# A graph kernel's strip and weight blocks laid out tile by tile, with a third buffer of one-hots

## The chip, the cores and the metric

The kernel runs on one core of one Trainium2 chip, written by hand in Bass: each engine (TensorE, called PE here; VectorE, DVE; ScalarE, ACT; GpSimd, POOL; SyncE, SP) has its own program, and they meet at semaphores. The metric is device time in microseconds, from three runs; beside it stands one profiled execution with its trace.

## The reference, cut to what matters

Four graph layers on 3125 nodes of 96 features and 103125 directed edges sorted by their end `dst` (every node has its loop). After each layer comes a residual sum and a layer norm.

```python
x = layernorm(x + gcn0(x))        # sums over edges, no weights: in and out degrees, x @ W + b
x = layernorm(x + gcn3(x))        # three convolutions: dis[src] * w * dis[dst], each relu'd but the last
x = layernorm(x + resnorm(x))     # two convolutions without weights, graph norm, relu, residuals
x = layernorm(x + attention(x))   # per edge: q[dst] * k[src] * e, 8 heads, exp, sums over dst

def gcn_conv(x, src, dst, w, W, b):               # one of gcn3's three
    dis = rsqrt(segment_sum(w, dst))              # with loops of weight 1
    norm = dis[src] * w * dis[dst]
    return segment_sum((x @ W)[src] * norm[:, None], dst) + b
```

So a layer is a product of a 3125 x 3125 matrix with the features: the matrix counts edges in the first and third layer, and holds sums of edge weights in the second.

## The kernel before, in words

Nodes are cut into 25 tiles (`NT`) of 125 lanes (`LANES`). A node's tile is `hi`, its place in the tile `lo`. The kernel has four stages.

**`examine_edges`** loads the edge list, checks that it is sorted and close-packed, and works out numbers that later stages use as addresses: `ring_col` (the first column of a quad in the ring) and `in_reach` (the place of an edge group within its quad), both times `NT`.

**`add_edges`** (the edge stage) builds both matrices. Edges come in groups of 128, one per partition; eight groups are a batch `g` (`G = 8`, 101 batches), four are a quad `q` (202 quads). For a batch DVE writes one-hot rows: `hot_lo` (the lane of `src`, and the same row times three bf16 parts of the weight), `hot` (200 columns: the tile of `src` and one of 8 places of `dst`) and `hot_hi`. PE multiplies them into a PSUM bank `ps_four[q % 3]` of 2 x 500 columns, a table of counts and one of weights: 25 tiles for each of 20 nodes (`REACH`). A matmul of a group (L748, L754) writes 200 neighbouring columns from the place that `in_reach` names; two matmuls of zeros (L744) clear the rest. ACT copies the bank, but for its first node, to the `strip` in SBUF (L666), DVE adds the first node's column (L830), and the bank is free. The strip is a ring of 4 x 125 nodes; its layout is node outside, tile inside, `strip[:, table, node * NT + tile]`. When a block of 125 nodes `b` is full, DVE adds the loops (L835), SP stores the weights to `w_blocks[b]` (L610), ACT converts the counts to bf16 tile by tile in five pieces (L682: `by_tile` reads every 25th value) and SP stores them (L612). The engines run rounds `r` of four batches; block `b` is finished in the first batch of round `b + 2` and converted in its second to fourth; ACT begins round `r` with a wait for the store of block `r - 3`. One-hots have two buffers: DVE writes batch `g + 1` only when PE is through with batch `g - 1`.

```python
if g > 0:
    dve.wait_ge(multiplied, 2 * g)      # body(): before the lanes of batch g + 1
lanes(g + 1, s)
```

**`graph_layers`** runs six passes of 25 jobs (one per block): pass 0, 4 and 5 with counts in bf16, passes 1 to 3 with weights in f32. SP loads a block's table ahead (L1056, L1061: four buffers each). A weighted job is 25 f32 matmuls into `acc[j % 2]` (L1298; the trace shows two instructions for each), whose moving operand is one tile of the table with nodes 25 values apart:

```python
nc.tensor.matmul(acc[j % 2][0:D, 0:L], g[(k - 1) % 2][0:L, t, :], w_tab[s][0:L, :, t], ...)
```

ACT copies the sum (L1190), PE multiplies it by the layer's weights within the next job, at its tile 6 (L1278), DVE finishes the block (L1469 on); in the third weighted pass DVE also normalises it to `x` (L1457), which PE turns at tile 21 of that next job (L1287). The next pass needs these rows in its first job. Each engine's order is written out by hand.

**`attention_windowed`** then gathers rows per edge with POOL's indirect DMAs (L2376); the change leaves it alone.

The functions that the change touches:

Of the kernel before, what the change touches and what calls it, by code (L numbers as in the profile page):

```python
# [16 lines left out]
F32 = mybir.dt.float32  # L17
BF16 = mybir.dt.bfloat16
I32 = mybir.dt.int32
# [31 lines left out]
LANES = N // NT  # L51
SLOTS_B = 4
# [467 lines left out]
def add_edges(nc, key, dst_f, ring_col, in_reach, parts, hi_f, strip, x_lanes, ident, ci, x, w_blocks, c_blocks, last_stored,  # L520
# [6 lines left out]
    with ctx:  # L527
        mem = Phase(nc, ctx, "add_edges")
        counts = mem.sb("counts", [P, NT, P], BF16)
        hot_lo = [mem.sb(f"hot_lo{s}", [P, 4, G, P], BF16) for s in range(2)]  # L530
        hot = [mem.sb(f"hot{s}", [P, G, PLACES], BF16) for s in range(2)]
        hot_hi = [mem.sb(f"hot_hi{s}", [P, G, NT + 1], BF16) for s in range(2)]
# [4 lines left out]
        piece = mem.sb("piece", [P, ET], BF16)  # L537
        high2 = parts[:, 3, :].bitcast(BF16).rearrange("p (e two) -> p e two", two=2)
        middle2 = parts[:, 1, :].bitcast(BF16).rearrange("p (e two) -> p e two", two=2)
        iota_i = mem.sb("iota_i", [P, PLACES], I32)  # L540
# [4 lines left out]
        noughts = mem.sb("noughts", [1, NT * REACH], BF16)  # L545
# [35 lines left out]
        HEAD, OVERLAP = slice(0, REACH * NT), slice(RING * NT, (RING + REACH) * NT)  # L581
# [11 lines left out]
        def slot(q):  # L593
            return slice((q % SLOTS_B) * LANES * NT, (q % SLOTS_B + 1) * LANES * NT)

        def by_tile(b, n):

            first = (b % SLOTS_B * LANES + n * PIECE) * NT
            return strip[:, 0, first:first + PIECE * NT].rearrange("p (c t) -> p t c", t=NT)

        def last_part(n):

            return last_counts[:, :, n * PIECE:(n + 1) * PIECE], by_tile(NT - 1, n)
# [20 lines left out]
        def _(pool):  # L624
# [3 lines left out]
            nc.gpsimd.memset(strip[:, :, OVERLAP], 0.0).then_inc(ends_clear, 1)  # L628
            for b in range(0, NT - 2, SLOTS_B):
                pool.wait_ge(folded, b // SLOTS_B + 1)  # L630
                nc.gpsimd.memset(strip[:, :, OVERLAP], 0.0).then_inc(overlap_clear, 1)
                pool.wait_ge(head_converted, b + 1)
                pool.wait_ge(weights_stored[0], 16 * (b // SLOTS_B + 1))
                nc.gpsimd.memset(strip[:, :, HEAD], 0.0).then_inc(ends_clear, 1)
# [4 lines left out]
        def _(act):  # L639
# [14 lines left out]
            def columns(first, end):  # L654

                why = "a node number less RING times the multiples of RING up to it, times the number of tiles"
                _, at = nc.values_load_multi_w_load_instructions(ring_col[0:1, first:end], engines=(mybir.EngineType.Activation,),
                                                                 min_val=0, max_val=(RING - 1) * NT, skip_runtime_bounds_check_because=why)
                ats.update(zip(range(first, end), at))

            def copy(q):
# [4 lines left out]
                nc.scalar.activation(strip[:, :, bass.ds(ats.pop(q) + NT, (REACH - 1) * NT)], ps_four[q % BANKS][:, :, NT:REACH * NT],  # L666
                                     ACT.Copy).then_inc(copied, 1)

            def scaled(g):

                act.wait_ge(lo_ready, g + 1)
                for j in range(BY_ACT, G):
                    done = nc.scalar.activation(hot_lo[g % 2][:, 1, j, :], hot_lo[g % 2][:, 0, j, :], ACT.Copy, scale=parts[:, 0, g * G + j:g * G + j + 1])
                done.then_inc(parts_ready, 1)

            def convert(b, n):
# [5 lines left out]
                done = nc.scalar.activation(counts[:, :, n * PIECE:(n + 1) * PIECE], by_tile(b, n), ACT.Copy)  # L682
# [37 lines left out]
        def _(pe):  # L720
            pe.wait_ge(noughts_ready, 2)
            for k in range(54):
                nc.tensor.matmul(ps_four[k % 2][:, 0, 0:NT * REACH], nought[:], noughts[:], start=True, stop=True)

            def spots(g):

                why = "the first node of the place of a tile in the reach of its four, cut off at its end, times the number of tiles"
                _, at = nc.values_load_multi_w_load_instructions(in_reach[0:1, G * g:G * g + G], engines=(mybir.EngineType.PE,), min_val=0,
                                                                 max_val=(REACH - WINDOW) * NT, skip_runtime_bounds_check_because=why)
                return at  # L730

            def batch(g):

                s, at = g % 2, spots(g)
                for u in range(2):
# [6 lines left out]
                    both = ps_four[q % BANKS]  # L742
# [2285 lines left out]
```

## Time and profile before

| | us |
|---|---|
| median of three runs (2813.59 to 2816.76) | 2816.56 |
| profiled execution, own time | 2817.09 |
| its span, first to last instruction | 2815.1 |

Busy time in the span: PE 2373.0 us (84%), its weight loads (PEld) 1987.3, DVE 1234.0, ACT 1012.7, POOL 820.9. Busy PE includes time in which matmuls are slow or wait inside the array, since their ends are modelled. The granted clock is that of PE: 1.00 is 2.4 GHz, 0.50 is 1.2 GHz; its mean is 0.796. In rows of the order of time, an entry gives its start, its length and a count of merged instructions; two successive starts on PE tell what an instruction really costs there.

### The profile page before, as it was taken

How to read it: one execution, taken by the hardware profiler on the slowest of the kernel's cores; microseconds unless marked ns; L12 is line 12 of the kernel's file. 1: busy time of each engine (PE TensorE's matmuls, PEld its weight loads, DVE VectorE, ACT ScalarE, POOL GpSimd, SP SyncE). 2: the span in 40 equal slices, each digit the busy share in tenths (PEclk: the TensorE clock that was granted, in tenths of full speed). 3: DMA queues.
4: the chain of work that ended last, by engine and by line, in shares of the span. 5: the costliest groups of instructions: out<-in, count | busy, mean ns of one | idle time of the engine just before them, and what ended most of it. 6: DMA issues, size and time to landing. Idle time of an engine off the chain costs nothing. (4 is left out here: it accounts for less than half of the span.)

```text
span 2815.1 us, 44309 instructions
## 1 busy us (share of the span) xinstructions
PE 2373.0 (84%) x14784; PEld 1987.3 (71%) x14784; DVE 1234.0 (44%) x3469; ACT 1012.7 (36%) x2088; POOL 820.9 (29%) x860
## 2 busy tenths in 40 slices
PE   7888888699999999999999896677777777777775
PEld 4666666478888888888887784666776776677665
DVE  6877778561000000012222324555555555555554
ACT  4999999731000000000001213334343444344342
POOL 0000000100000000000000001677777777777775
PEclk9999999899999999999999996555555555555555
DMA  1332323584333333333343571755555555555552
GB/s 47 128 130 118 135 117 127 182 279 164 137 137 137 137 140 140 142 142 139 138 166 118 177 242 59 196 156 162 161 161 157 164 164 156 161 161 160 154 162 73
DMA packets 149136, 417.12 MB, mean 148 GB/s; under 512 B 50818, under 2 KB 70296, under 8 KB 136088
## 3 DMA queue, kind: packets, MB, share of 16 engines
q1 hardware_dynamic: 110126, 334.76, 34.9%
q0 software_dynamic: 38784, 79.48, 10.9%
q8 instruction: 125, 2.05, 0.3%
q14 instruction: 101, 0.83, 0.1%
HBM read 347.71 MB, written 66.43 MB: 147 GB/s over the span
## 5 line engine op out<-in xcount | busy, mean ns | idle before, releaser
L1298 PE MATMUL graph_layers_acc<-graph_layers_w_tab,graph_layers_g 125*96 125x125 f32 x3750 | 868.0, 406 | 0.0
L2376 POOL DMA_INDIRECT attention_windowed_vkv<-kv_dram,ttention_windowed_vsrc x808 | 783.7, 970 | 247.0 <-issue 225.6
L1298 PEld LDWEIGHTS graph_layers_acc<-graph_layers_w_tab,graph_layers_g 125*96 125x96 f32 x3750 | 672.3, 181 | 163.2
L2467 PE MATMUL attention_windowed_vps_e<-attention_windowed_vwe,attention_windowed_vattr 97*128 97x96 f32 x1616 | 403.7, 431 | 111.6 <-DVE ttention_windowed_vscore L2542 85.0
L2481 PE MATMUL attention_windowed_vps_s<-attention_windowed_hot,attention_windowed_vmsg 128*104 128x32 f32 x1616 | 319.8, 362 | 184.6 <-DVE attention_windowed_vmsg L2546 161.5
L2481 PEld LDWEIGHTS attention_windowed_vps_s<-attention_windowed_hot,attention_windowed_vmsg 128*104 128x104 f32 x1616 | 297.4, 289 | 215.9 <-DVE attention_windowed_vmsg L2546 187.3
L2467 PEld LDWEIGHTS attention_windowed_vps_e<-attention_windowed_vwe,attention_windowed_vattr 97*128 97x128 f32 x1616 | 366.1, 331 | 118.2 <-issue 118.1
L1469 DVE SCALAR_TENSOR_TENSOR graph_layers_z<-graph_layers_prod,graph_layers_dis,graph_layers_b 125x96 f32<-125x96 f32 x75 | 23.8, 318 | 746.4 <-PE graph_layers_prod L1278 746.4
L1128 POOL CAST graph_layers_g<-graph_layers_w_tab 125x480 bf16<-125x480 f32 x4 | 2.3, 583 | 1186.3 <-ACT graph_layers_w_tab L1175 1179.5
L754 PE MATMUL add_edges_ps_four<-add_edges_hot,add_edges_hot_lo 128*128 128x200 bf16 x2424 | 315.5, 251 | 0.0
L2409 ACT ACTIVATE attention_windowed_vmsg<-ttention_windowed_vscore 128x32 f32<-128x32 f32 x202 | 46.3, 229 | 596.9 <-DVE ttention_windowed_vscore L2542 596.9
L1190 ACT COPY graph_layers_aggT<-graph_layers_acc 96x125 f32<-96x125 f32 x75 | 19.6, 261 | 595.9 <-PE graph_layers_acc L1298 595.9
L2536 DVE TENSOR_TENSOR attention_windowed_vprod<-attention_windowed_vkv,attention_windowed_vps_q 128x384 f32<-128x384 f32 x202 | 111.5, 552 | 263.1 <-DMA attention_windowed_vkv<-kv_dram,ttention_windowed_vsrc 259.0
L748 PE MATMUL add_edges_ps_four<-add_edges_hot,add_edges_hot_lo 128*128 128x200 bf16 x808 | 206.3, 255 | 0.0
L666 ACT ACTIVATE strip<-add_edges_ps_four 128x950 f32 x202 | 192.5, 953 | 27.6 <-PE add_edges_ps_four L754 23.4
L1310 PE MATMUL graph_layers_acc<-graph_layers_g,graph_layers_c_tab 125*128 125x288 bf16 (+1 forms) x1400 | 194.3, 288 | 0.7 <-DVE graph_layers_g L1484 0.7
L754 PEld LDWEIGHTS add_edges_ps_four<-add_edges_hot,add_edges_hot_lo 128*128 128x128 bf16 x2424 | 172.1, 98 | 0.9
L682 ACT ACTIVATE add_edges_counts<-strip 128x625 bf16<-128x625 f32 x120 | 163.8, 1406 | 6.7 <-DVE strip L835 6.7
L1310 PEld LDWEIGHTS graph_layers_acc<-graph_layers_g,graph_layers_c_tab 125*128 125x128 bf16 x1400 | 137.7, 99 | 34.7 <-DVE graph_layers_g L1484 1.0
L744 PE MATMUL add_edges_ps_four<-add_edges_noughts,add_edges_nought 1*128 1x300 bf16 x404 | 86.7, 294 | 78.8 <-DVE add_edges_hot L795 56.2
L2404 ACT ACTIVATE attention_windowed_hot_T<-attention_windowed_far,attention_windowed_one 96x512 bf16<-96x512 f32 x202 | 145.8, 722 | 6.5
L2400 ACT ACTIVATE attention_windowed_far<-attention_windowed_vdrow,minus_node 96x512 f32<-96x512 f32 x202 | 142.6, 706 | 10.8 <-DMA ttention_windowed_q_rows<-q_dram 10.8
(246 smaller groups left out, 2577.6 us busy)
## 6 DMA issues: line engine op xcount, KB each, us to landing
graph_layers_w_tab<-w_blocks SPq DMA_DIRECT2D x75, 1562.5 KB
graph_layers_c_tab<-c_blocks SPq DMA_DIRECT2D x56, 800.0 KB
attention_windowed_vattr<-in_attr_T SPq DMA_DIRECT2D x202, 192.0 KB, 2.7
attention_windowed_vdrow<-dstf_dram SPq DMA_DIRECT2D x202, 192.0 KB, 3.2
w_blocks<-strip SPq DMA_DIRECT2D x24, 1562.5 KB, 5.3
c_blocks<-add_edges_counts SPq DMA_DIRECT2D x24, 800.0 KB, 3.3
first_table<-c_blocks SPq DMA_DIRECT2D x19, 800.0 KB, 4.8
attention_windowed_vkv<-kv_dram,ttention_windowed_vsrc POOLq DMA_INDIRECT x808
```

The costliest lines, as they stand in the source:

```text
L666: nc.scalar.activation(strip[:, :, bass.ds(ats.pop(q) + NT, (REACH - 1) * NT)], ps_four[q % BANKS][:, :, NT:REACH * NT], ACT.Copy).then_in ...
L682: done = nc.scalar.activation(counts[:, :, n * PIECE:(n + 1) * PIECE], by_tile(b, n), ACT.Copy)
L748: nc.tensor.matmul(cells[:, 0], hot_lo[s][:, 0, e, :], hot[s][:, e, :], start=False, stop=m == Q4 - 1)
L754: last = nc.tensor.matmul(cells[:, 1], hot_lo[s][:, 1 + part, e, :], hot[s][:, e, :], start=False, stop=m == Q4 - 1 and part == 2)
L1298: return nc.tensor.matmul(acc[j % 2][0:D, 0:L], g[(k - 1) % 2][0:L, t, :], w_tab[s][0:L, :, t], start=t == 0, stop=t == NT - 1)
L1310: return nc.tensor.matmul(acc[j % 2][:, 0:width], c_tab[s][0:L, t, :], g3[0:L, t, 0:width], start=t == 0, stop=t == NT - 1)
L2376: nc.gpsimd.indirect_dma_start(out=kv[s][:, k, :], out_offset=None, in_=kv_dram, in_offset=bass.IndirectOffsetOnAxis(ap=src4[s][:, k:k + 1 ...
L2400: nc.scalar.activation(far[s % 2][:], drow[:, s, :], ACT.Abs, bias=minus_node[0:Q_LANES, bass.ds(q, 1)]).then_inc(far_ready, 1)
L2404: nc.scalar.activation(hot_T[s][:].rearrange("p k e -> p (k e)"), far[s % 2][:], ACT.Relu, scale=-1.0, bias=one[0:Q_LANES]).then_inc(hot_T ...
L2467: nc.tensor.matmul(ps_e[s % BANKS][:, k, :], attr[:, s, k * P:(k + 1) * P], wes[:], start=True, stop=True)
L2481: last = nc.tensor.matmul(ps_s[s % 2], msg[s][:, k, :], hot[s][:, k, :], start=k == 0, stop=k == Q4 - 1)
L2536: nc.vector.tensor_tensor(prod[:], kv[s][:, :, 0:D], ps_q[s % BANKS][:], ALU.mult)
```

## The change

The strip turns from node-outside to tile-outside: `strip[:, table, tile, PAD + node]`, with `PAD = 3` columns ahead of the ring; the 128 columns of a block end with its 125 nodes. PSUM banks, `ring_col`, `in_reach` and the columns of `hot` follow: a quad's bank is 25 tiles of 20 nodes, and a group's matmul writes 25 runs of 8. A block of weights is stored as 25 runs of 128 columns per partition and loaded as such, so `w_blocks` and `w_tab` grow from 3125 to 3200 columns, and the weighted matmul reads 125 neighbouring values. One-hots get a third buffer (`HOTS = 3`); `third2` takes the place of the dead `key`, and `iota_i` and `piece` lie in the third `hot` until it is first written. The zeros for PE are cut to 300 columns, so the warm-up is 80 matmuls of 300 columns in place of 54 of 500. The core of the diff:

```diff
+PAD = P - LANES
...
+        HOTS = 3
+        hot_lo = [mem.sb(f"hot_lo{s}", [P, 4, G, P], BF16) for s in range(HOTS)]
...
-        third2 = mem.sb("third2", [P, ET, 2], BF16)
+        third2 = key[:].bitcast(BF16).rearrange("p (e two) -> p e two", two=2)
...
+        spare = hot[HOTS - 1][:].rearrange("p g n -> p (g n)")
+        iota_i = spare[:, 0:2 * PLACES].bitcast(I32)
+        piece = spare[:, 2 * PLACES:2 * PLACES + ET]
...
-        noughts = mem.sb("noughts", [1, NT * REACH], BF16)
+        noughts = mem.sb("noughts", [1, NT * (REACH - WINDOW)], BF16)
...
         def slot(q):
-            return slice((q % SLOTS_B) * LANES * NT, (q % SLOTS_B + 1) * LANES * NT)
+            return slice(PAD + (q % SLOTS_B) * LANES, PAD + (q % SLOTS_B + 1) * LANES)
-        def by_tile(b, n):
-            first = (b % SLOTS_B * LANES + n * PIECE) * NT
-            return strip[:, 0, first:first + PIECE * NT].rearrange("p (c t) -> p t c", t=NT)
+        def by_piece(b, n):
+            first = PAD + b % SLOTS_B * LANES + n * PIECE
+            return strip[:, 0, :, first:first + PIECE]
+        def by_node(banks):
+            return banks[:, :, 0:NT * REACH].rearrange("p c (t n) -> p c t n", n=REACH)
...
-                sp.dma_start(w_blocks[b], strip[:, 1, slot(b)]).then_inc(weights_stored[b % SLOTS_B], 16)
+                sp.dma_start(w_blocks[b].rearrange("p (t c) -> p t c", c=P), strip[:, 1, :, slot(b).stop - P:slot(b).stop]).then_inc(weights_stored[b % SLOTS_B], 16)
...
-            nc.gpsimd.memset(strip[:, :, OVERLAP], 0.0).then_inc(ends_clear, 1)
+            nc.gpsimd.memset(strip[:, :, :, OVERLAP], 0.0).then_inc(ends_clear, 1)
...
-                nc.scalar.activation(strip[:, :, bass.ds(ats.pop(q) + NT, (REACH - 1) * NT)], ps_four[q % BANKS][:, :, NT:REACH * NT],
+                nc.scalar.activation(strip[:, :, :, bass.ds(ats.pop(q) + 1, REACH - 1)], by_node(ps_four[q % BANKS])[:, :, :, 1:REACH],
...
-                done = nc.scalar.activation(counts[:, :, n * PIECE:(n + 1) * PIECE], by_tile(b, n), ACT.Copy)
+                done = nc.scalar.activation(counts[:, :, n * PIECE:(n + 1) * PIECE], by_piece(b, n), ACT.Copy)
...
-            for k in range(54):
-                nc.tensor.matmul(ps_four[k % 2][:, 0, 0:NT * REACH], nought[:], noughts[:], start=True, stop=True)
+            for k in range(80):
+                nc.tensor.matmul(ps_four[k % 2][:, 0, 0:NT * (REACH - WINDOW)], nought[:], noughts[:], start=True, stop=True)
...
-                    both = ps_four[q % BANKS]
+                    both = by_node(ps_four[q % BANKS])
                     for table in range(2):
-                        nc.tensor.matmul(both[:, table, PLACES:NT * REACH], nought[:], noughts[:, PLACES:], start=True, stop=False)
+                        nc.tensor.matmul(both[:, table, :, WINDOW:REACH], nought[:], noughts[:], start=True, stop=False)
                     for m in range(Q4):
                         e = Q4 * u + m
-                        cells = both[:, :, 0:PLACES] if m == 0 else both[:, :, bass.ds(at[e], PLACES)]
+                        cells = both[:, :, :, 0:WINDOW] if m == 0 else both[:, :, :, bass.ds(at[e], WINDOW)]
...
-                cells = strip[:, :, bass.ds(ats.pop(q), NT)]
-                nc.vector.tensor_tensor(cells, cells, ps_four[q % BANKS][:, :, 0:NT], ALU.add).then_inc(column_added, 1)
+                cells = strip[:, :, :, bass.ds(ats.pop(q), 1)]
+                nc.vector.tensor_tensor(cells, cells, by_node(ps_four[q % BANKS])[:, :, :, 0:1], ALU.add).then_inc(column_added, 1)
...
-                loop = strip[0:LANES, 1, slot(b)].rearrange("p (c t) -> p c t", t=NT)[:, :, b]
+                loop = strip[0:LANES, 1, b, slot(b)]
...
                     if more:
-                        if g > 0:
-                            dve.wait_ge(multiplied, 2 * g)
+                        if g + 1 >= HOTS:
+                            dve.wait_ge(multiplied, 2 * (g + 2 - HOTS))
                         lanes(g + 1, s)
...
-        w_tab = [mem.sb(f"w_tab{s}", [P, LANES, NT]) for s in range(W_SLOTS)]
+        w_tab = [mem.sb(f"w_tab{s}", [P, NT, P]) for s in range(W_SLOTS)]
...
-                    return nc.tensor.matmul(acc[j % 2][0:D, 0:L], g[(k - 1) % 2][0:L, t, :], w_tab[s][0:L, :, t], start=t == 0, stop=t == NT - 1)
+                    return nc.tensor.matmul(acc[j % 2][0:D, 0:L], g[(k - 1) % 2][0:L, t, :], w_tab[s][0:L, t, PAD:P], start=t == 0, stop=t == NT - 1)
...
-                nc.vector.reduce_sum(wsum[:, some], wrow[:, some, :], axis=AX.X).then_inc(wsum_ready, 1)
+                nc.vector.reduce_sum(wsum[:, some], wrow[:, :, some].rearrange("b t c -> b c t"), axis=AX.X).then_inc(wsum_ready, 1)
...
-            nc.scalar.activation(in_reach[:], reach[0:1], ACT.Copy, scale=float(NT))
+            nc.scalar.activation(in_reach[:], reach[0:1], ACT.Copy)
...
-    w_blocks = dram("w_blocks", [NT, P, NT * LANES])
+    w_blocks = dram("w_blocks", [NT, P, NT * P])
...
-        strip = until_added.enter_context(nc.sbuf_tensor("strip", [P, 2, (RING + REACH) * NT], F32))
+        strip = until_added.enter_context(nc.sbuf_tensor("strip", [P, 2, NT, PAD + RING + REACH], F32))
```

## Rows read from the trace of the kernel before

**Rows 1.** Busy us by stretch: PE, PEld, DVE, ACT, POOL; granted clock; DMA share; GB/s
```profile
120.00:220.00 100.00, 82.33 (x917) 63.55 (x915) 78.29 (x193) 94.34 (x150) 1.86 (x2) 1.00 0.30 123
...
545.00:640.00 95.00, 92.02 (x710) 72.05 (x711) 60.50 (x271) 32.77 (x120) 1.74 (x3) 0.95 0.82 283
...
620.00:640.00 20.00, 19.29 (x147) 15.29 (x146) 12.31 (x60) 9.29 (x36) 0.00 (x0) 1.00 0.94 371
...
640.00:929.00 289.00, 289.00 (x1301) 232.92 (x1300) 15.80 (x55) 10.04 (x38) 0.00 (x0) 1.00 0.39 137
...
1760.00:2815.00 1055.00, 757.65 (x4065) 718.30 (x4065) 591.94 (x1618) 412.07 (x906) 783.84 (x809) 0.50 0.57 157
```

**Rows 2.** line L1298: duration ns min/median/max, first and last start
```profile
L1298 PEld LDWEIGHTS graph_layers_acc<-graph_layers_w_tab,graph_layers_g x3750: 161/182/187, 637.3 to 1507.1; 125*96 125x96 f32 x198
L1298 PE MATMUL graph_layers_acc<-graph_layers_w_tab,graph_layers_g x3750: 384/406/424, 637.5 to 1507.4; 125*96 125x125 f32 x198
```

**Rows 3.** order of time, 1100 to 1130 us, PE: start us, us, instruction
```profile
1103.44 0.37 PE L1278 MATMUL graph_layers_prod<-graph_layers_w,graph_layers_aggT 96*125 96x96 f32 x2
...
1114.97 0.37 PE L1278 MATMUL graph_layers_prod<-graph_layers_w,graph_layers_aggT 96*125 96x96 f32 x2
```

**Rows 4.** order of time, PE, 1630 to 1650 us
```profile
1643.18 0.38 PE L1275 MATMUL graph_layers_prod<-graph_layers_aggT,graph_layers_w 96*96 96x125 f32 x2
...
1643.40 2.27 PE L1310 MATMUL graph_layers_acc<-graph_layers_g,graph_layers_c_tab 125*128 125x288 bf16 x17
...
1646.60 0.38 PE L1275 MATMUL graph_layers_prod<-graph_layers_aggT,graph_layers_w 96*96 96x125 f32 x2
...
1646.81 1.15 PE L1310 MATMUL graph_layers_acc<-graph_layers_g,graph_layers_c_tab 125*128 125x288 bf16 x8
```

**Rows 5.** order of time, 1400 to 1412 us, third weighted pass
```profile
1405.72 0.37 PE L1278 MATMUL graph_layers_prod<-graph_layers_w,graph_layers_aggT 96*125 96x96 f32 x2
...
1408.03 0.33 DVE L1457 TENSOR_SCALAR x<-graph_layers_y,graph_layers_mv,graph_layers_sd 125x96 f32<-125x96 f32 x1
```

**Rows 6.** groups of instructions: count, busy us, mean ns, idle before
```profile
L1190 ACT COPY graph_layers_aggT<-graph_layers_acc 96x125 f32<-96x125 f32 x75 | 19.6, 261 | 595.9 <-PE graph_layers_acc L1298 595.9
```

**Rows 7.** line L610, stores of weight blocks: first and last issue, landing
```profile
L610 SPq DMA_DIRECT2D w_blocks<-strip x24: 319/319/343, 73.3 to 522.2; - x24
...
DMA to landing us min/median/max: 5.2/5.3/6.1
```

**Rows 8.** groups of instructions, ACT in the edge stage and before
```profile
L682 ACT ACTIVATE add_edges_counts<-strip 128x625 bf16<-128x625 f32 x120 | 163.8, 1406 | 6.7 <-DVE strip L835 6.7
...
L666 ACT ACTIVATE strip<-add_edges_ps_four 128x950 f32 x202 | 192.5, 953 | 27.6 <-PE add_edges_ps_four L754 23.4 <-ACT strip L666 4.3
...
L643 ACT ACTIVATE add_edges_piece<-parts 128x808 bf16<-128x808 f32 x1 | 0.9, 876 | 1.0 <-DVE parts L764 1.0
...
L2100 ACT ACTIVATE first_node<-dst_i 1x202 int32<-1x202 int32 x1 | 0.6, 573 | 1.3 <-DMA dst_i<-in_dst_cols 1.3
```

**Rows 9.** groups of instructions, DVE, strided and not
```profile
L835 DVE TENSOR_TENSOR strip<-strip,ident 125x125 f32<-125x125 f32 x25 | 10.2, 407 | 0.9
...
L1474 DVE TENSOR_TENSOR graph_layers_y<-graph_layers_z,x 125x96 f32<-125x96 f32 x25 | 6.5, 258 | 2.3
```

**Rows 10.** order of time, PE, 40 to 80 us: two starts of a quad
```profile
49.75 0.42 PE L744 MATMUL add_edges_ps_four<-add_edges_noughts,add_edges_nought 1*128 1x300 bf16 x2
...
69.15 0.42 PE L744 MATMUL add_edges_ps_four<-add_edges_noughts,add_edges_nought 1*128 1x300 bf16 x2
```

**Rows 11.** busy us by stretch, while tables of attention are stored
```profile
1730.00:1740.00 10.00, 5.60 (x18) 3.71 (x17) 6.23 (x27) 4.49 (x14) 4.72 (x7) 0.75 0.35 104
```

**Rows 12.** groups of instructions, warm-up on PE
```profile
L723 PE MATMUL add_edges_ps_four<-add_edges_noughts,add_edges_nought 1*128 1x500 bf16 x54 | 22.7, 617 | 3.8 <-POOL add_edges_noughts L627 3.8
```

**Rows 13.** order of time, weight loads of PE, 1630 to 1650 us
```profile
1646.47 0.28 PEld L1275 LDWEIGHTS graph_layers_prod<-graph_layers_aggT,graph_layers_w 96*96 96x96 f32 x2
1646.71 0.95 PEld L1310 LDWEIGHTS graph_layers_acc<-graph_layers_g,graph_layers_c_tab 125*128 125x128 bf16 x8
```

More of the change, by code:

```diff
@@ L654, in columns @@
             def columns(first, end):
-                why = "a node number less RING times the multiples of RING up to it, times the number of tiles"
+                why = "a node number less RING times the multiples of RING up to it, plus PAD"
                 _, at = nc.values_load_multi_w_load_instructions(ring_col[0:1, first:end], engines=(mybir.EngineType.Activation,),
-                                                                 min_val=0, max_val=(RING - 1) * NT, skip_runtime_bounds_check_because=why)
+                                                                 min_val=0, max_val=PAD + RING - 1, skip_runtime_bounds_check_because=why)
                 ats.update(zip(range(first, end), at))
@@ L721, in _ @@
             pe.wait_ge(noughts_ready, 2)
-            for k in range(54):
-                nc.tensor.matmul(ps_four[k % 2][:, 0, 0:NT * REACH], nought[:], noughts[:], start=True, stop=True)
+            for k in range(80):
+                nc.tensor.matmul(ps_four[k % 2][:, 0, 0:NT * (REACH - WINDOW)], nought[:], noughts[:], start=True, stop=True)
             def spots(g):
-                why = "the first node of the place of a tile in the reach of its four, cut off at its end, times the number of tiles"
+                why = "the first node of the place of a tile in the reach of its four, cut off at its end"
                 _, at = nc.values_load_multi_w_load_instructions(in_reach[0:1, G * g:G * g + G], engines=(mybir.EngineType.PE,), min_val=0,
-                                                                 max_val=(REACH - WINDOW) * NT, skip_runtime_bounds_check_because=why)
+                                                                 max_val=REACH - WINDOW, skip_runtime_bounds_check_because=why)
                 return at
             def batch(g):
-                s, at = g % 2, spots(g)
+                s, at = g % HOTS, spots(g)
                 for u in range(2):
@@ L764, in _ @@
             nc.vector.tensor_tensor(parts[:, 2, :], parts[:, 2, :], high2[:, :, 0], ALU.subtract).then_inc(rest_ready, 1)
-            for s in range(2):
+            for s in range(HOTS):
                 nc.vector.memset(hot_lo[s][:, 0, :, LANES + 1:P], 0.0)
@@ L768, in _ @@
             dve.drain()
-            for s in range(2):
+            for s in range(HOTS):
                 nc.vector.memset(hot_lo[s][:, 0, :, LANES + 1:LANES + 2], 1.0)
@@ L817, in columns @@
             def columns(first, end):
-                why = "a node number less RING times the multiples of RING up to it, times the number of tiles"
+                why = "a node number less RING times the multiples of RING up to it, plus PAD"
                 _, at = nc.values_load_multi_w_load_instructions(ring_col[0:1, first:end], engines=(mybir.EngineType.DVE,),
-                                                                 min_val=0, max_val=(RING - 1) * NT, skip_runtime_bounds_check_because=why)
+                                                                 min_val=0, max_val=PAD + RING - 1, skip_runtime_bounds_check_because=why)
                 ats.update(zip(range(first, end), at))
@@ L2152, in _ @@
             nc.vector.tensor_scalar(turn[:], by_four(dst_f[0:1])[:, :, 0], 1.0 / RING, -0.499, ALU.mult, ALU.add)
-            nc.vector.tensor_scalar(start[:], by_four(dst_f[0:1])[:, :, 0], float(NT), None, ALU.mult)
+            nc.vector.tensor_scalar(start[:], by_four(dst_f[0:1])[:, :, 0], float(PAD), None, ALU.add)
             dve.wait_ge(block_f_ready, 1)
@@ L2161, in _ @@
             dve.drain()
-            nc.vector.scalar_tensor_tensor(ring_col[:], turn[:], -float(RING * NT), start[:], ALU.mult, ALU.add)
+            nc.vector.scalar_tensor_tensor(ring_col[:], turn[:], -float(RING), start[:], ALU.mult, ALU.add)
             dve.wait_ge(off_block_ready, 1)
```

46 lines of the change are left out of this document (22 added, 24 removed).

## The prediction

> **What bounds the kernel now.** I read the busy time by stretch first, then single lines, then the order of single instructions. The kernel falls into four stages. In the edge stage, for which the stretch from 120 to 220 us stands, ACT is busy 94 us, PE 82, DVE 78 [rows 1]. In the first graph pass (545 to 640 us) the DMA carries 283 GB/s and PE is nearly full [rows 1]. In the three weighted passes PE is busy for all of the 289 us from 640 on while the granted clock is 1.00 (2.4 GHz) and DVE and ACT together need 26 [rows 1]. From 1760 us the attention runs to the end at a granted clock of 0.50 (1.2 GHz), with POOL busy 784 of 1055 us [rows 1]; the change touches no instruction there. So two stages can move: the weighted passes, where PE alone sets the time, and the edge stage, where ACT is the fullest engine.
>
> **The weighted passes.** They hold 3750 matmul instructions of L1298 (75 jobs, 25 tiles, two instructions for an f32 matmul), from 637.5 to 1507.4 us: 870 us [rows 2]. One job runs from one L1278 to the next, 11.53 us [rows 3]; two instructions of L1278 take 0.21 of it, so one of L1298 takes (11.53 - 0.21)/50 = 226 ns. Its moving operand is `w_tab[0:L, :, t]`: 125 f32 values, 100 bytes apart. The same trace has an f32 matmul of the same width over neighbouring values: L1275, 125 moving columns, 96 stationary ones, same clock. Its two instructions start 0.22 and 0.21 us before the next matmul [rows 4], so 107.5 ns each, less than half. After the change the operand is `w_tab[0:L, t, 3:128]`, neighbouring values. I take 107.5 ns: 3750 x (226 - 107.5) = 444 us less. The bounds are 105 and 115 ns (the step of 0.01 us in these starts, and a stream of 50 that may flow worse than a pair): 454 to 416 us.
>
> What could be late next in a job of 50 x 0.1075 + 0.21 = 5.6 us? The tables: 128 x 25 x 128 x 4 bytes = 1.64 MB per job asks 293 GB/s. The trace shows 371 GB/s at a DMA share of 0.94 and 283 at 0.82 [rows 1], which is 345 to 395 at a full share, so the loads (four slots, three jobs ahead) fit, at about 85%. If 283 were all they get, a job takes 5.8 us and 15 us come back. The chain behind a product in the third pass: L1278 starts at 1405.72, `x` is written at 1408.36 [rows 5], 2.6 us, and is wanted at matmul 21, fifteen tiles (3.2 us) after the product; it fits. So does the product at tile 6, 1.3 us into the job, behind a copy of 0.26 us [rows 6].
>
> **The edge stage.** A round is four batches, eight quads of edge groups, and one block. The first and the last of 24 stores of weights are issued at 73.3 and 522.2 us [rows 7]: 23 rounds of 19.5 us. ACT's 94.3% of it are 18.4 us. Five conversions of 625 values at 1406 ns belong to it [rows 8]; they read f32 100 bytes apart. L666 moves 950 neighbouring values in 953 ns, L643 808 in 876; L2100 reads 202 values 16 bytes apart in 573. So apart costs ACT about twice, and a conversion of 625 in runs of 25 should fall to about 720 ns: 5 x 0.69 = 3.4 us, leaving ACT 15.0 us. The eight copies of a round now write runs of 19; no row has that shape. They could cost nothing more, or, at L682's 2.25 ns for each value, 1.2 us more each; a run of 19 is nearest to L666, so I add 0.05 us each, and ACT stands at 15.4.
>
> DVE's 78.3% are 15.3 us. Its add of one column (L830) goes from runs of 25 to single values. A strided add of 125 values takes 407 ns, one of 96 neighbouring ones 258 [rows 9], which is 0.9 ns more per value; 50 values make 0.05 us, eight of them 0.4. L835 loses its stride, 0.1 less. DVE: 15.6 us. If a single value cost three times that, 0.7 us more.
>
> PE: before conversions begin, ten quads run from 49.75 to 69.15 us (the first and the eleventh start [rows 10]), 1.94 each, 15.5 a round. So three engines need 15.4 to 15.6. They wait for each other in order (PE for one-hots, ACT for PE, DVE for ACT's copy, PE for DVE's column); today the fullest one reaches 94%, and a third buffer lets DVE start a batch's lanes without waiting for PE's last. I take 96%: 16.2 us, and 24 x (19.5 - 16.2) = 79 us less. Without effect of the third buffer it is 16.6 and 70 us. Bounds: 15.5 us (96 less), and 19.5 (nothing).
>
> Stores: a block is now 3200 runs of 512 bytes. The transfer lands after 5.3 us today [rows 7]. Between 1730 and 1740 us stores of 768 and 576 byte runs move 104 GB/s at a share of 0.35 [rows 11], 297 at a full one: 5.5 us for 1.64 MB, some 8 us to landing. A block is finished in the first batch of a round and ACT waits for its store before the next round, three batches or 12 us on; SP's store of counts follows only after the conversions. So both are covered; at twice the price (11 us and 2.5 to landing) the cover is gone and a round gains about 2 us, 48 in all.
>
> Warm-up: 54 matmuls of 500 columns take 22.7 us [rows 12] on PE ahead of the first quad. 80 of 300 at the same 0.84 ns per column are 20.2: 2.5 less. The third pair of memsets, the tables that share memory (their last readers run before the first batch of the third buffer), POOL's memsets in runs of 20, `reduce_sum` over strided rows (8 x 0.5 us, at worst twice) and the register scales lie beside PE work: nothing.
>
> **Sum** against the profiled execution's own 2817.1 us (span 2815.1; the median of the timed runs is 0.5 lower, which changes nothing): 2817.1 - 444 - 79 - 2.5 = 2292 us.
>
> **Rivals.** First, writes to PSUM in runs. A matmul of the edge stage wrote 200 neighbouring columns; now it writes 25 runs of 8, twenty columns apart. No row shows such a write. On the read side a stride costs 226 - 107.5 = 119 ns for 125 columns [rows 3, 4], 0.95 per column. One break per run would make 24 ns on each of 18 matmuls of a quad (16 of 200 columns, two noughts of 12-column runs): 0.43 us, a quad of 2.37, a round of 19.0, and the edge stage gives only 12 us: 2359 us. The Trainium skill (Advanced Engine Details and Errata, PSUM Cachelines) says that any non-contiguous pattern slows matmuls significantly, and also that every two neighbours should be contiguous for best throughput. By its first half this rival holds, by its second half the forecast, since runs of 8 keep their pairs; no run here shows it. Where every column pays 0.95, a matmul gains 190 ns, a quad takes 5.36, a round 42.9, and the stage is 561 us longer: 2817 - 444 - 2.5 + 561 = 2932 us, slower than before. It decides from about 157 ns per matmul on (a round of 38.1 us). Against it: a column costs that on the read side only where no neighbour follows, and seven of eight columns keep theirs.
>
> Second, the weight loads hold PE. L1298's LDWEIGHTS last 182 ns [rows 2]; if they ran one after the other, the passes could not go below 3750 x 0.182 + 19 = 702 us: 168 less, 2568 us. The Trainium skill (Perfetto Trace Analysis, Identifying the Most-Contended Engine) takes the share of LDWEIGHTS as the measure of how near PE is to its limit, and by it 78% would leave little. Against it: two loads of L1275 lie within 0.28 us and the next begins 0.24 us after the first [rows 13], so loads overlap.
>
> Third, the edge stage gains nothing because another wait takes the conversions' place (DVE behind copies, or the store): 2371 us.
>
> **How the numbers follow.** Forecast 2292 (own range 2255 to 2335): 0.70. Edge stage halved or void (first rival's mild form, third): 0.17, 2340 to 2375. Weight loads: 0.06, 2568. Harder PSUM prices that still leave a gain: 0.04. Slower, 2932: 0.03. The range 2250 to 2390 leaves out under 2 in 10. A change within 0.2% is what a measurement can't tell: faster 0.96, same 0.01, slower 0.03.
>
> **What would show it.** Successive L1298 starts 107 ns apart, and the last 425 us after the first; conversions near 720 ns; store to store near 16.2 us with quads of 1.94; DMA share near 0.85 in the weighted passes. A spacing above 150 ns, PE gaps on table loads, or quads above 2.2 us would make the prediction wrong.

## The result and the profile after

The changed kernel takes 2317.18 us (median of 4 runs, 2310.76 to 2320.45) against 2816.66 us before in the same comparison: a ratio of 0.8225, 95% interval 0.8206 to 0.8244. The profiled execution takes 2317.69 us, its span is 2315.9 us. The forecast was 2292 us. Lines below are those of the changed kernel; L1298 is now L1305, L744 L750, L748 L754, L754 L760, L610 L616, L666 L672, L682 L688, L787 L793, L795 L801, L830 L836, L835 L841 and L1278 L1285. A quad's "noughts" are its two matmuls of zeros (L750).

The 499.2 us between the two spans, by stage: the first quad starts 2.7 us earlier (43.5 to 40.8); first quad to last L841 takes 440.3 us in place of 490.3, 50.0 less; from there to the first weighted matmul 2.4 more; the weighted matmuls 417.5 in place of 869.9, 452.4 less; the rest 3.5 more. The ends of the edge stage before and after:

```profile
L835 DVE TENSOR_TENSOR strip<-strip,ident x25: 394/405/430, 72.8 to 533.8; 125x125 f32<-125x125 f32 x25
```
```profile
L841 DVE TENSOR_TENSOR strip<-strip,ident x25: 287/290/291, 70.6 to 481.1; 125x125 f32<-125x125 f32 x25
```

Single executions spread by a few us between stages: the same stretch from the last L841 to the first weighted matmul was 106.1 us here and 102.4 in a second profiled execution.

Busy time by stretch, with columns as in [rows 1]: a part of the edge stage, the weighted passes, the attention.

```profile
90.00:450.00 360.00, 341.55 (x3691) 268.37 (x3691) 315.47 (x778) 320.37 (x606) 9.57 (x10) 1.00 0.44 145
590.00:1000.00 410.00, 410.00 (x3857) 409.89 (x3856) 87.13 (x336) 34.52 (x130) 0.00 (x0) 1.00 0.81 295
1270.00:2300.00 1030.00, 754.93 (x4056) 716.22 (x4056) 583.85 (x1600) 408.77 (x893) 780.61 (x806) 0.50 0.59 160
```

In the weighted passes DMA has gone from 137 GB/s [rows 1] to 295 at a share of 0.81, and PE still has no gap. In the edge stage the fullest engine is PE now (95% against ACT's 89%); ACT was at 94% in [rows 1].

The weighted matmuls' line, answering [rows 2], and two jobs in order of time, answering [rows 3]:

```profile
L1305 PEld LDWEIGHTS graph_layers_acc<-graph_layers_w_tab,graph_layers_g x3750: 159/163/165, 587.1 to 1004.6; 125*96 125x96 f32 x198
L1305 PE MATMUL graph_layers_acc<-graph_layers_w_tab,graph_layers_g x3750: 267/270/348, 587.2 to 1004.7; 125*96 125x125 f32 x198
```
```profile
721.65 0.36 PE L1285 MATMUL graph_layers_prod<-graph_layers_w,graph_layers_aggT 96*125 96x96 f32 x2
...
721.85 5.50 PE L1305 MATMUL graph_layers_acc<-graph_layers_w_tab,graph_layers_g 125*96 125x125 f32 x50
...
727.18 0.36 PE L1285 MATMUL graph_layers_prod<-graph_layers_w,graph_layers_aggT 96*125 96x96 f32 x2
```

A job is 5.53 us where it was 11.53; (5.53 - 0.20)/50 = 107 ns for each of the 50 matmul instructions.

The groups of the edge stage, answering [rows 8, 9], and the stores of weight blocks, answering [rows 7]:

```profile
L672 ACT ACTIVATE strip<-add_edges_ps_four 128x950 f32 x202 | 198.1, 981 | 59.7 <-PE add_edges_ps_four L760 49.1 <-issue 9.0 <-ACT strip L672 1.1
...
L688 ACT ACTIVATE add_edges_counts<-strip 128x625 bf16<-128x625 f32 x120 | 83.3, 735 | 5.2 <-DVE strip L841 5.2
...
L836 DVE TENSOR_TENSOR strip<-strip,add_edges_ps_four 128x50 f32 x202 | 48.1, 238 | 41.0 <-ACT strip L672 40.0 <-issue 0.6
...
L841 DVE TENSOR_TENSOR strip<-strip,ident 125x125 f32<-125x125 f32 x25 | 7.2, 290 | 0.9
```
```profile
L616 SPq DMA_DIRECT2D w_blocks<-strip x24: 524/525/616, 70.9 to 468.1; - x24
...
DMA to landing us min/median/max: 7.3/7.6/9.0
```

Conversions have halved, from 1406 to 735 ns. Yet 23 rounds take 397.2 us, 17.27 each, where 16.2 was forecast. ACT now waits 49.1 us for PE's quads; before it was 23.4 [rows 8].

Two things in the trace can be that missing microsecond, the quads of PE and a stop of VectorE. First the quads. In order of time, one quad, from its noughts to those of the next; L754 begins each of its four groups of five matmuls:

```profile
241.50 0.42 PE L750 MATMUL add_edges_ps_four<-add_edges_noughts,add_edges_nought 1*128 1x300 bf16 x2
...
241.86 0.26 PE L754 MATMUL add_edges_ps_four<-add_edges_hot,add_edges_hot_lo 128*128 128x200 bf16 x1
...
242.24 0.27 PE L754 MATMUL add_edges_ps_four<-add_edges_hot,add_edges_hot_lo 128*128 128x200 bf16 x1
...
242.68 0.28 PE L754 MATMUL add_edges_ps_four<-add_edges_hot,add_edges_hot_lo 128*128 128x200 bf16 x1
...
243.13 0.26 PE L754 MATMUL add_edges_ps_four<-add_edges_hot,add_edges_hot_lo 128*128 128x200 bf16 x1
...
243.60 0.42 PE L750 MATMUL add_edges_ps_four<-add_edges_noughts,add_edges_nought 1*128 1x300 bf16 x2
```

The first group takes 0.38 us, the second and third 0.44 and 0.45. By the edge list (targets are sorted) their windows of eight columns start at places 0, 5, 9 and 12 of twenty. Over the stage, of the first three groups of 200 quads, 456 start at an even place and nearly all take 0.36 to 0.38 us, 144 at an odd one and nearly all take 0.44 or 0.45. A quad with no wait in it takes 1.94 us and 0.08 more for each odd group; 217 of the 808 groups are odd.

The second is VectorE, at the start of a round. First its wait row of the kernel before, between 90 and 500 us (us in total, times, longest); then, of the changed kernel in order of time, the first one-hots of two rounds (in brackets the idle time before them), and TensorE a batch after the first:

```profile
DVE add_edges_hot_lo L787 <- issue: 31.8, 21, 1.5
```
```profile
206.96 0.68 DVE L793 TENSOR_TENSOR add_edges_hot_lo<-add_edges_lane_of,add_edges_lo 128x1008 bf16<-128x1008 bf16 x1 [1.40 <-PE add_edges_ps_four L760]
...
225.18 0.68 DVE L793 TENSOR_TENSOR add_edges_hot_lo<-add_edges_lane_of,add_edges_lo 128x1008 bf16<-128x1008 bf16 x1 [1.15 <-PE add_edges_ps_four L760]
```
```profile
211.75 0.42 PE L750 MATMUL add_edges_ps_four<-add_edges_noughts,add_edges_nought 1*128 1x300 bf16 x2 [0.60 <-DVE add_edges_hot L801]
```

Once a round VectorE stands still: for 1.5 us in the kernel before, for 0.5 to 1.4 us in the changed one, where 20 such stops between 90 and 450 us make 23.8 us, 1.2 each. In the second fence PE is named in the brackets, but the quads of that buffer were long done: it is where VectorE loads the round's eight column positions into registers, which the profile doesn't count as busy (the last experiments test this). A batch later PE waits 0.6 us for one-hots.

### The profile page after: what moved, and what is told of

Read it like the earlier page. It is cut to its first block and busy times, and to the rows that moved or that the text cites. A ratio compares the mean times of both kernels' runs of the same rounds, so it can differ in the third digit from the quotient of the medians.

```text
span 2315.9 us, 44363 instructions
## 1 busy us (share of the span) xinstructions
PE 1924.3 (83%) x14810; PEld 1717.2 (74%) x14810; DVE 1236.9 (53%) x3471; ACT 941.4 (41%) x2088; POOL 820.6 (35%) x860
## 5 line engine op out<-in xcount | busy, mean ns | idle before, releaser
L1305 PE MATMUL graph_layers_acc<-graph_layers_w_tab,graph_layers_g 125*96 125x125 f32 x3750 | 415.4, 270 | 0.0
L1305 PEld LDWEIGHTS graph_layers_acc<-graph_layers_w_tab,graph_layers_g 125*96 125x96 f32 x3750 | 404.2, 163 | 0.1
L760 PE MATMUL add_edges_ps_four<-add_edges_hot,add_edges_hot_lo 128*128 128x200 bf16 x2424 | 328.3, 256 | 0.0
L672 ACT ACTIVATE strip<-add_edges_ps_four 128x950 f32 x202 | 198.1, 981 | 59.7 <-PE add_edges_ps_four L760 49.1
L754 PE MATMUL add_edges_ps_four<-add_edges_hot,add_edges_hot_lo 128*128 128x200 bf16 x808 | 210.3, 260 | 0.0
L760 PEld LDWEIGHTS add_edges_ps_four<-add_edges_hot,add_edges_hot_lo 128*128 128x128 bf16 x2424 | 176.6, 99 | 0.5
L755 PE MATMUL add_edges_ps_odeg<-add_edges_hot_hi,add_edges_hot_lo 128*128 128x26 bf16 x808 | 145.8, 181 | 0.0
L679 ACT ACTIVATE add_edges_hot_lo<-add_edges_hot_lo,parts 128x128 bf16<-128x128 bf16 x404 | 127.8, 390 | 7.4 <-DVE add_edges_hot_lo L793 6.9
L1197 ACT COPY graph_layers_aggT<-graph_layers_acc 96x125 f32<-96x125 f32 x75 | 19.5, 260 | 273.2 <-PE graph_layers_acc L1305 273.2
```

The costliest lines, as they stand in the source:

```text
L672: nc.scalar.activation(strip[:, :, :, bass.ds(ats.pop(q) + 1, REACH - 1)], by_node(ps_four[q % BANKS])[:, :, :, 1:REACH], ACT.Copy).then_i ...
L754: nc.tensor.matmul(cells[:, 0], hot_lo[s][:, 0, e, :], hot[s][:, e, :], start=False, stop=m == Q4 - 1)
L755: last = nc.tensor.matmul(ps_odeg[:], hot_lo[s][:, 0, e, :], hot_hi[s][:, e, :], start=g == 0 and e == 0, stop=g == NG - 1 and e == G - 1)
L760: last = nc.tensor.matmul(cells[:, 1], hot_lo[s][:, 1 + part, e, :], hot[s][:, e, :], start=False, stop=m == Q4 - 1 and part == 2)
L1305: return nc.tensor.matmul(acc[j % 2][0:D, 0:L], g[(k - 1) % 2][0:L, t, :], w_tab[s][0:L, t, PAD:P], start=t == 0, stop=t == NT - 1)
```

## The experiments

All are edits of the changed kernel. "Last addition" is the last L841, the end of the edge stage; a round is the stores' first to last issue over 23. In brackets the 95% interval of a ratio. Whole times of different groups of runs differ by a few us without a cause in the edit: `two_buffers` takes 7.4 us less than the changed kernel with a last addition 1.5 us later. What an edit does to the stage is therefore read from the last addition.

| kernel | us | ratio to before | round us | last addition us |
|---|---|---|---|---|
| changed | 2317.18 | 0.8225 (0.8206 to 0.8244) | 17.27 | 481.1 |
| after_again | 2313.81 | 0.8219 (0.8206 to 0.8231) | 17.28 | 481.1 |
| w_stride25 | 2766.88 | 0.9824 (0.9808 to 0.9841) | 17.23 | 479.7 |
| w_strides | 2614.23 | one run | 17.26 | 481.4 |
| convert_strided | 2362.84 | 0.8389 (0.8375 to 0.8404) | 19.47 | 530.3 |
| psum_broken | 2533.51 | one run | 26.10 | 706.4 |
| even | 2304.36 | 0.8183 (0.8171 to 0.8195) | 17.07 | 477.0 |
| odd | 2331.78 | 0.8288 (0.8276 to 0.8299) | 17.94 | 502.1 |
| two_buffers | 2309.74 | 0.8214 (0.8202 to 0.8225) | 17.29 | 482.6 |
| warm0 | 2299.76 | 0.8168 (0.8157 to 0.8179) | 17.38 | 473.1 |
| even_warm0 | 2300.52 | 0.8170 (0.8157 to 0.8182) | 17.17 | 469.9 |
| even_no_loads | 2285.68 | one run | 16.20 | 456.3 |
| even_warm0_early_loads | 2283.36 | 0.8115 (0.8102 to 0.8127) | 16.40 | 453.2 |

**The moving operand alone (w_stride25, w_strides).**

```
-  w_tab[s][0:L, t, PAD:P]
+  at = t if by == NT else 100 * t            # by = NT; in w_strides 2, 4, NT
+  w_tab[s][:].rearrange("p t c -> p (t c)")[0:L, at:at + (L - 1) * by + 1:by]
```

> One part undone: the weighted passes' matmuls read their 125 moving values 100 bytes apart again, from the same table that is loaded in the same way (their sums are not those of the blocks). Theory (the distance between the moving values set the pace): the starts go back from 111 to 232 ns apart (870 us over 3750), the three passes from 417 to 870 us, and the run takes 2317 + 452 = 2769 us. Rival (what was gained came from the blocks' loads or from the weight loads beside the matmuls): 2317 to 2400 us.

> The first weighted pass reads its moving values 8 bytes apart, the second 16 bytes, the third 100 bytes (the sums are not those of the blocks); each pass takes 139 us with neighbours. Theory (every value that isn't a neighbour of the last costs a read of its own): all three passes take 285 to 290 us, the run 2317 + 452 = 2769 us. Rival (the price grows with the distance: two values of a 16-byte piece still come together): 8 bytes 139 to 215 us, 16 bytes more, 100 bytes 290 us.

The first kernel's line, and of the second 100 us of each pass, grouped by line (count, busy us, mean ns):

```profile
L1308 PE MATMUL graph_layers_acc<-graph_layers_w_tab,graph_layers_g x3750: 383/406/425, 582.5 to 1451.5; 125*96 125x125 f32 x198
```
```profile
L1308 PE MATMUL graph_layers_acc<-graph_layers_w_tab,graph_layers_g 125*96 125x125 f32 x866 | 99.9, 274 | 0.0
...
L1308 PE MATMUL graph_layers_acc<-graph_layers_w_tab,graph_layers_g 125*96 125x125 f32 x442 | 100.3, 402 | 0.0
...
L1308 PE MATMUL graph_layers_acc<-graph_layers_w_tab,graph_layers_g 125*96 125x125 f32 x431 | 100.2, 406 | 0.0
```

With the table's loads, its layout and the instructions of the weight loads as they are now, the distance alone brings back 869.0 us and the 406 ns of [rows 2]: the whole gain of the passes is the distance of the moving values. The weight loads last 182 ns again, as in [rows 2], so their length follows the matmuls. The price of the distance is a step: 8 bytes apart nearly nothing (115 ns per matmul with the products between, the pass 145 us in place of 138), 16 bytes apart already double (226 ns, 284 us in place of 138), 100 bytes hardly more than that (232 ns, 291 us in place of 141). So the first theory of w_strides failed. Its rival held in that two values of a 16-byte piece still come together, but not in that the price grows with the distance: from 16 to 100 bytes it hardly does. The Trainium skill (Advanced Engine Details and Errata, SBUF Cachelines) says that full pace needs at least two hits on each 16-byte line; the trace agrees, 145 us with two values to a line and 284 with one.

**The conversions alone (convert_strided).**

```
-  by_piece(b, n)
+  parts[:].rearrange("p v e -> p (v e)")[:, 0:PIECE * NT].rearrange("p (c t) -> p t c", t=NT)
```

> One part undone: the conversions of the counts read single values 100 bytes apart again, from a table that no longer changes (the counts they store are not the counts of the edges), and write as now. Theory (the conversions' strided reading was ScalarE's cost): a conversion takes 1.40 us in place of 0.735, ScalarE has 5 x 0.67 = 3.3 us more per round of 17.3, and with 15.4 us of its own work a round goes to 19.3 to 19.7 us: 2317 + 23 x 2.2 = 2367 us. Rival (the round is held by TensorE's and VectorE's work, ScalarE had slack): 17.5 to 18 us per round, 2322 to 2333 us.

```profile
L689 ACT ACTIVATE add_edges_counts<-parts x120: 1359/1402/1504, 70.3 to 529.8; 128x625 bf16<-128x625 f32 x120
```

That line (duration min/median/max) is back at the old price, and the round at 19.47 us, the 19.5 of [rows 7]. The edge stage's gain is thus the conversions' reading; with them at the old price, everything else that the change does to the stage comes out at nothing together.

**Writing to PSUM (even, odd, psum_broken).** The starts of the windows are rounded in the set-up, behind the limits of `reach`; in the third kernel each column is written alone. (Drains between the lines are left out.)

```
   even (odd: + 0.25, and then 1 less with 0 as the least):
+  nc.vector.tensor_scalar(reach[:], reach[:], 0.5, -0.25, ALU.mult, ALU.add)
+  nc.vector.tensor_scalar(reach[:], reach[:], 12582912.0, None, ALU.add)
+  nc.vector.tensor_scalar(reach[:], reach[:], 12582912.0, None, ALU.subtract)
+  nc.vector.tensor_scalar(reach[:], reach[:], 2.0, None, ALU.mult).then_inc(reach_ready, 1)
   psum_broken:
+  cells = cells.rearrange("p v t n -> p v n t")
```

> Every run of eight columns starts at an even place of PSUM (the start is rounded down to an even number for all four groups of a quad; four more operations of VectorE in the set-up, some 0.6 us each). Theory (a run of 8 that starts at an odd place costs TensorE some 20 ns per matmul of 200 columns): all groups of five matmuls take 0.37 us, none 0.44; 217 groups times 0.08 us = 17 us less TensorE work, a round goes from 17.3 to about 16.6 us, and with 2 us more in the set-up the run takes about 2302 us. Rival (ScalarE and VectorE at 88 to 89% of the stage hold it, and TensorE's slower groups lie in its waits): groups may become even, but a round stays at 17.3 us and the run at 2317 to 2320 us. Rival (the 0.44 us groups come from something else, such as copies out of PSUM at the same time): the 0.44 us groups stay.

> Every run of eight columns of the groups 1 to 3 of a quad starts at an odd place (606 groups in place of 217; group 0 stays at place 0; six more operations of VectorE in the set-up). Theory (odd starts cost): a quad takes 1.94 + 3 x 0.08 = 2.18 us, the 389 further odd groups cost 389 x 0.08 = 31 us, a round is 18.5 to 18.7 us, and the run takes about 2350 us. Rival (TensorE's time does not decide the round): 2317 to 2325 us. Rival (the start does not matter): 2320 us and the groups as before.

> The four matmuls of 200 columns of each group write each column 80 bytes from the last, in place of 25 runs of 8 neighbours (the counts land at other places). The first rival of the prediction had as its extreme 0.95 ns per column, 190 ns per matmul: a quad near 5 us, a round of 40 us or more, 2317 + 570 = 2890 us. Theory from the groups at odd starts (0.07 us for 4 matmuls of 25 runs, so some 0.7 us per 1000 further pairs of columns: what is paid is each pair of places that is touched): 200 pairs in place of 100, 70 to 85 ns per matmul, a quad of 3.1 to 3.3 us, a round of 25 to 26.5 us, 2510 to 2540 us. Rival (no price for broken writing): 2317 us.

Two successive quads of `even`, and of `odd`:

```profile
303.10 0.42 PE L750 MATMUL add_edges_ps_four<-add_edges_noughts,add_edges_nought 1*128 1x300 bf16 x2
...
305.04 0.42 PE L750 MATMUL add_edges_ps_four<-add_edges_noughts,add_edges_nought 1*128 1x300 bf16 x2
```
```profile
301.90 0.42 PE L750 MATMUL add_edges_ps_four<-add_edges_noughts,add_edges_nought 1*128 1x300 bf16 x2
...
304.09 0.42 PE L750 MATMUL add_edges_ps_four<-add_edges_noughts,add_edges_nought 1*128 1x300 bf16 x2
```

In `even` quads with no wait in them take 1.94 us whatever their starts were before, in `odd` 2.19: the start is the cause of the 0.44 us groups. In `psum_broken` quads follow each other every 3.27 us:

```profile
301.34 0.42 PE L750 MATMUL add_edges_ps_four<-add_edges_noughts,add_edges_nought 1*128 1x300 bf16 x2
...
304.61 0.43 PE L750 MATMUL add_edges_ps_four<-add_edges_noughts,add_edges_nought 1*128 1x300 bf16 x2
```

(3.27 - 1.94)/16 = 83 ns for each matmul of 200 columns, which is 200 columns at 0.42 ns once more. One price fits all three: 0.83 ns for each pair of neighbouring places that is touched, 100 pairs in runs that start even, 125 where they start odd (+21 ns reckoned, (2.19 - 1.94)/12 = 21 ns measured), 200 where every column stands alone. The Trainium skill's rule that the prediction cited (Advanced Engine Details and Errata, PSUM Cachelines) holds in its second half, that every two neighbours should be contiguous; its first half, that any non-contiguous pattern slows matmuls significantly, does not hold for the runs of eight in `even`, whose quads take the 1.94 us of [rows 10].

The round, though, moved little: 17.07 us with even starts against a theory of 16.6, 17.94 with odd ones against 18.5 to 18.7 (there PE's quads alone need 8 x 2.19 = 17.5). What PE saves in `even` it waits for one-hots, as its row from 90 to 450 us in `even` and then in the changed kernel says:

```profile
PE add_edges_ps_four L750 <- DVE add_edges_hot L801: 27.8, 42, 2.3
```
```profile
PE add_edges_ps_four L750 <- DVE add_edges_hot L801: 11.0, 15, 1.4
```

**The third buffer (two_buffers).**

```
-  if g + 1 >= HOTS: dve.wait_ge(multiplied, 2 * (g + 2 - HOTS))
+  if g > 0:         dve.wait_ge(multiplied, 2 * g)
```

> The one-hots stay in three buffers, but VectorE waits for TensorE as with two, one batch earlier. The prediction put the third buffer at 16.6 against 16.2 us per round, 10 us: 2327 us. Rival (with TensorE at 95% of the stage the third buffer is worth more, because each stop of VectorE is at once one of TensorE): a round goes back towards 18 us, 2335 us. Rival (the third buffer does nothing): 2317 us.

VectorE's waits for TensorE ahead of a batch, between 90 and 450 us, in this kernel and in the changed one:

```profile
DVE add_edges_hot_lo L793 <- PE add_edges_ps_four L760: 38.0, 53, 1.1
```
```profile
DVE add_edges_hot_lo L793 <- PE add_edges_ps_four L760: 23.8, 20, 1.4
```

VectorE waits more often (53 times against 20, which are its stops for the registers), yet the round is 17.29 us and the stage 1.5 us longer; the times are the same within their intervals. The third buffer is worth next to nothing here.

**The warm-up (warm0).** `for k in range(80)` becomes `range(0)`.

> The 80 matmuls on zeros ahead of the edge stage are left out. In the trace VectorE has the first batch of one-hots ready 10 us before the first quad begins, and the matmuls on zeros run at 0.84 ns per column throughout. Theory (TensorE is late by those 10 us and the zeros do not bring the clock up): the first quad starts about 10 us earlier at 0.84 ns per column, the clock rises about as long after that as now, and the run takes 2307 us. Rival (the zeros do count towards the clock, so that the first quads run slow for longer, or VectorE and ScalarE are late anyway): 2313 to 2322 us.

In order of time, the first two quads of the changed kernel, and of `warm0`:

```profile
40.82 0.70 PE L750 MATMUL add_edges_ps_four<-add_edges_noughts,add_edges_nought 1*128 1x300 bf16 x2
...
44.84 0.68 PE L750 MATMUL add_edges_ps_four<-add_edges_noughts,add_edges_nought 1*128 1x300 bf16 x2
```
```profile
30.14 0.68 PE L750 MATMUL add_edges_ps_four<-add_edges_noughts,add_edges_nought 1*128 1x300 bf16 x2 [12.95 <-DVE add_edges_hot L801]
...
34.13 0.68 PE L750 MATMUL add_edges_ps_four<-add_edges_noughts,add_edges_nought 1*128 1x300 bf16 x2
```

The first quad takes 4.0 us in both, at 0.84 ns per column, the pace of 1.2 GHz. The view of busy time prints a granted clock of 1.00 there, but for want of a record: the first record of the clock in the trace begins at 45.8 us (36.5 us in `warm0`), at 2.4 GHz. There groups come down to 0.37 us, 5.1 us after the first quad begins with the zeros and 6.5 us without. The zeros themselves are 80 matmuls of 300 columns:

```profile
L729 PE MATMUL add_edges_ps_four<-add_edges_noughts,add_edges_nought 1*128 1x300 bf16 x80 | 20.2, 452 | 3.6 <-POOL add_edges_noughts L633 3.6
```

So 20 us of matmuls on zeros at 0.84 ns per column gave 1.4 us and, with the first quad 10.7 us later than it could be, cost more; of the gain 8.0 us are left at the stage's end.

**VectorE's register loads (even_warm0, even_no_loads, even_warm0_early_loads, beside after_again).**

```
   even_no_loads (the calls of columns() are gone):
-  cells = strip[:, :, :, bass.ds(ats.pop(q), 1)]
+  cells = aside[:, :, :, 0:1]
   even_warm0_early_loads (columns() no longer at the start of body):
+  if k == batches[-1] and r < LAST_ROUND:
+      columns(8 * r + 2, min(8 * r + 10, 2 * NG - 2))
   add_column(2 * g - 1)
```

`even_warm0` joins the edits of `even` and `warm0`; `even_no_loads` has the even starts as well, `even_warm0_early_loads` the even starts and no zeros.

> The changed kernel as it is, on the same chip as the three others of this group, so that differences of 5 to 15 us between them can be read: 2317 us, as before.

> Even starts and no matmuls on zeros ahead of the edge stage, together. Theory (both work on different stretches of the stage): even starts give 4 to 6 us after their 2 us of set-up (edge stage alone, last addition 481.1 to 477.0 us), the missing warm-up 8 to 10 us (481.1 to 473.1 us): last addition near 469 us, 2304 us for the run. Rival (both take the same slack): no less than the better of the two, last addition near 473 us, 2308 us.

> Even starts, and VectorE's additions of the first column go to one fixed column beside the strip, so that it loads no positions into registers (the first column of every quad is left out of the blocks). In the trace VectorE stands still for 1.4 us once a round, where it loads the eight positions of a round, and TensorE then waits 0.65 us for one-hots. Theory (with even starts VectorE is the fullest engine: 15.1 us busy and 1.4 us of this stop per round of 17.1 us): a round goes to 16.0 to 16.3 us, the stage is 18 to 25 us shorter. Rival (ScalarE's copies and conversions hold the round): 16.9 to 17.1 us.

> Even starts, no warm-up, and VectorE loads the positions of the next round ahead of the last column addition of a round, where it otherwise waits 0.2 to 1.4 us for ScalarE's copy, instead of at the start of the round. Theory (VectorE is the fullest engine, and the stop of 1.4 us then covers a wait of 0.57 us on average): 23 x 0.5 = 12 us less than with the two other edits alone, some 2292 us. Rival (the loads only move the wait to the next copy): as with the two other edits alone, 2304 us.

The gains of `even` and `warm0` at the stage's end nearly add up (481.1 to 469.9 is 11.2; 4.1 and 8.0 alone), but the times of `even_warm0` and `warm0` can't be told apart. Without the loads the round falls to 16.20 us, with the loads moved to 16.40, and the stops before L793 are gone from VectorE's waits in both; in the second, all but 0.5 us of VectorE's waits from 90 to 450 us are for ScalarE's copies:

```profile
DVE strip L836 <- ACT strip L672: 30.9, 40, 3.6
```

`even_no_loads` also shortens the addition itself by 0.03 us, 0.24 per round, so the moved loads are the cleaner test. Both have even starts; what moving the loads gives with the starts as they are was not tested, and PE, whose quads need 8 x 1.94 + 0.7 = 16.2 us a round there, may then hold the round. On the same chip `even_warm0_early_loads` takes 30.4 us less than the changed kernel; the edge stage accounts for 27.9 of them.

## Why the prediction was nearly right

- **Weighted passes: right.** 452 us against 444 (416 to 454): 107 ns per matmul as taken from L1275, 11.53 - 5.53 = 6.00 us per job times 75 is 450. The loads fit (share 0.81 against 0.85). `w_stride25` shows the mechanism by itself. The second rival is out: with loads of 163 ns the starts are 107 ns apart.
- **Conversions and additions: right.** 735 ns against 720, copies 28 ns dearer against 50, L836 36 against 50, L841 115 cheaper against 100. `convert_strided` shows that this is the edge stage's gain.
- **The round: the step that failed.** "So three engines need 15.4 to 15.6 ... I take 96%: 16.2 us" gave 79 us; the stage gave 50. Two of the three engines need more than that. VectorE needs more than its busy time: 315.47/360 x 17.27 = 15.1 us and 1.2 for the register loads, 16.3. The loads stood in the trace before, 31.8 us in 21 stops put down to "issue", 1.5 each, and were left out, because only counted work was added up. PE needs 15.5 us and 0.7 for odd starts, 16.2. With VectorE's 16.3 the same 96% gives 17.0 us for the 17.27 measured. Even starts alone give back 0.2 us; with the loads taken out or moved besides, the round is 16.20 or 16.40, about the forecast's 16.2.
- **First rival: true in part.** Runs of eight are free where they start even; odd ones cost 0.08 us a group, 0.7 us of PE per round, of which 0.2 us reach the round while VectorE's loads stand where they do. No row of the trace before has such a write, so the forecast's price of nothing was a choice that the trace did not decide. Its extreme, 190 ns per matmul, was too dear by a factor of two even for columns written alone (83 ns), and at 2534 us that kernel is still faster than the one before: no slower side could come from there.
- **Third buffer: wrong, without effect.** 0.4 us a round was counted for it; it gives 0.02.
- **Stores: right.** 7.6 us to landing against 8, and ACT's rows show no wait for them. **Warm-up:** 2.7 us against 2.5; that it could go altogether wasn't seen.

The misses add up: 29 us for the stage, 6 in the stretches between, less 8 in the weighted passes: 26 between the forecast and the profiled execution. That the gain of the passes came out larger than forecast hides part of the stage's miss. What holds a weighted matmul at 107 ns now is open: PE is full, its weight loads are busy for 409.89 of 410 us, and no run here separates the moving values from the weight loads.

## What to carry to other kernels

Read a stage's limit with the once-a-round stops in it: an engine's need is its busy time and its register loads, and these show only as idle time, put down to "issue" or to an engine long done. Before changing a layout, count how many values of one 16-byte piece a matmul reads in a row, and whether its runs in PSUM keep whole pairs; that decides between full and half pace. A wait that comes anyway is the place for such loads.

## What was not expected of the hardware

- A step, not a slope: against neighbours, a pass with f32 moving values 8 bytes apart takes 5% longer (145 us in place of 138), 16 bytes apart 105%, 100 bytes apart 107%.
- PSUM pairs: 0.83 ns for each pair touched; the parity of a run's start is worth 21 ns on a matmul of 200 columns in runs of eight.
- Loading eight positions into VectorE's registers stops it once a round, for 1.5 us in the kernel before and 0.5 to 1.4 us in the changed one; the profile doesn't count that as busy.
- Matmuls on zeros from one row ran at 0.84 ns per column for 20 us, and the first quad after them as well; the granted clock has its first record, at 2.4 GHz, 5 us after that quad begins.
